# Gate and up as seven half-depth products over two tiles (Strassen), with all K, V and Q projections first and the down and output projections at the end of each pair

## The edit

The two tiles of a pair and two of the 64 column blocks form a 2x2 block product whose depth is split in halves of eight 128-row blocks. Seven products of depth eight (W11, W22 and the sums S1, S2, S5, S6, S7 of weight quarters, against seven combinations of the activations) stand for eight. One unit is two column blocks of gate, or of up, for two tiles: 56 matmuls; there are 64 units in a pair and 2 pairs. For a unit GpSimd issues three casting loads of two quarters each and two loads that accumulate onto them, and subtracts W22 from W11. VectorE forms the four results from the products, in PSUM, in one shared sum in SBUF and in two buffers; half of the fused blocks go to HBM and come back.

K, V and Q of all tiles are projected first and stored in HBM, and the attention results too; attention of a pair's two tiles (32 heads in all) runs beside its gate and up, with the first half of a head's exponentials added by VectorE and the second by GpSimd. Down and output projection of both tiles end the pair. `ring` and `wab` (the weights of two units) lie on the same memory.

```diff
+        ring = [place("ring%d" % i, [128, DC, 128], BF16, a_ring + 4 * KB * i) for i in range(RING)]
+        wab = [place("wab%d" % i, [128, 7, HB, 128], BF16, a_ring + 14 * KB * i) for i in range(2)]
...
+        def load_unit(u, stage):
+            s, src = u % 2, (wud if u % 2 else wgd)[u // 2]
+            free, ready = w_free[s], w_ready[s]
+            if stage == 0:
+                for k, lo_, first in ((1, WS5, src[:, 0:4:2]), (2, WS6, src[:, 0:2]), (0, W11, src[:, 0:4:3])):
+                    wait("g", free[k])
+                    ready[k] = dma("g", l_w[s][k], lambda g, a=lo_, f=first: g.dma_start(wab[s][:, a:a + 2], f))
+            elif stage == 1:
+                for k, lo_, second in ((1, WS5, src[:, 1:4:2]), (2, WS6, src[:, 2:4])):
+                    wait("g", ready[k])
+                    ready[k] = dma("g", l_w[s][k], lambda g, a=lo_, f=second: g.dma_start(
+                        wab[s][:, a:a + 2], f, accum_op=ALU.add))
+            else:
+                wait("g", ready[0], free[3])
+                ready[3] = op("g", lambda g: g.tensor_sub(wab[s][:, WS1], wab[s][:, W11], wab[s][:, W22]))
...
+                wait("v", squared, cs_loaded[t], rp_free[r])
+                op("v", lambda v: v.tensor_mul(rpa[r][:], bank[:], cos_sb[t][:]))
+                op("v", lambda v: v.tensor_mul(rpb[r][0:64, :], bank[64:128, :], sin_sb[t][0:64, :]))
+                freed = op("v", lambda v: v.tensor_mul(rpb[r][64:128, :], bank[0:64, :], sin_sb[t][64:128, :]))
+                bank_free[b] = (squared, freed)
+                wait("g", freed, st_free[r])
+                rp_free[r] = op("g", lambda g: g.tensor_add(kst[r][:], rpa[r][:], rpb[r][:]))
+                wait("y", rp_free[r])
+                st_free[r] = dma("y", l_kst[r], lambda y: y.dma_start(dst, kst[r][:]))
...
+            sums = [(XP1, xn[0], 0, xn[1], HB, ALU.add), (XM3, xn[1], 0, xn[1], HB, ALU.subtract),
+                    (XM4, xn[0], HB, xn[0], 0, ALU.subtract), (XP6, xn[0], 0, xn[1], 0, ALU.add),
+                    (XP7, xn[0], HB, xn[1], HB, ALU.add)]
+            for h in range(H):
+                for t in range(NT):
+                    done = rotated(G + h, t, qscr[h, t], qmaxs[:, h % G, h // G, t:t + 1])
+                proj.release(G + h, done)
+                if h == 0:
+                    xop_ready.append(op("s", lambda s: s.activation(X[:, X11], xn[0][:, 0:HB, :], AF.Copy)))
+                    xop_ready.append(op("s", lambda s: s.activation(X[:, X22], xn[1][:, HB:DC, :], AF.Copy)))
+                if h % 2 and sums:
+                    slot, one, d1, two, d2, how = sums.pop(0)
+                    xop_ready.append(op("v", lambda v, s=slot, a=one, i=d1, b=two, k=d2, f=how: v.tensor_tensor(
+                        X[:, s], a[:, i:i + HB, :], b[:, k:k + HB, :], f)))
+                if h >= 13:
+                    w_free[0] = [proj.used[16]] * 4
+                    load_unit(0, h - 13)
...
+        def gate_up(p, pair_ready):
+            wait("t", *pair_ready)
+            X, U, m2, cb = xop[p], usum[p], m2c[p], cbuf[p]
+            th_ready = [None] * 4
+            m2_free, u_last = [None], [None]
+            cb_free, cb_turn = [None, None], [0]
+            later = []
+            def product(u, slot, piece, x, bank, start, stop, needs):
+                w = wab[u % 2]
+                wait("t", w_ready[u % 2][piece], *needs)
+                for d in range(HB - 1):
+                    mm(ps_f[bank][:], w[:, slot, d, :], X[:, x, d, :], start and d == 0, False)
+                    yield
+                done = mm_last(ps_f[bank][:], w[:, slot, HB - 1, :], X[:, x, HB - 1, :], False, stop)
+                while later:
+                    later.pop(0)()
+                return done
...
+            def result(u, k, src, ready, freed):
+                ic, up = 2 * (u // 2) + k // 2, u % 2
+                if not up:
+                    wait("s", ready, th_free[k])
+                    tanh = op("s", lambda s: s.activation(
+                        th[k][:], src, AF.Tanh, scale=sgh[:, ic:ic + 1]))
+                    def close():
+                        wait("v", ready, tanh)
+                        th_ready[k] = op("v", lambda v: v.scalar_tensor_tensor(
+                            th[k][:], th[k][:], 1.0, src, ALU.add, ALU.mult))
+                        freed(th_ready[k])
+                    later.append(close)
+                    return
+                wait("v", ready, th_ready[k])
+                if k % 2 == 0:
+                    dst = fuse_a[p][:, ic, :]
+                else:
+                    b = fst_turn[0] % 2
+                    fst_turn[0] += 1
+                    wait("v", fst_free[b])
+                    dst = fst[b][:]
+                th_free[k] = op("v", lambda v: v.scalar_tensor_tensor(
+                    dst, src, sgu[:, ic:ic + 1], th[k][:], ALU.mult, ALU.mult))
+                if k % 2 == 0:
+                    fuse_ready[ic] = th_free[k]
+                else:
+                    wait("y", th_free[k])
+                    stored[b] = fst_free[b] = dma("y", l_fst[b], lambda y: y.dma_start(fscr[p, :, ic, :], fst[b][:]))
+                freed(th_free[k])
+            def buffered(u, k, bank, sign, done):
+                i = cb_turn[0] % 2
+                cb_turn[0] += 1
+                wait("v", done, u_last[0], cb_free[i])
+                c = op("v", lambda v: v.tensor_tensor(cb[i][:], ps_f[bank][:], U[:], sign))
+                f_free[bank] = [c]
+                def freed(tok):
+                    cb_free[i] = tok
+                result(u, k, cb[i][:], c, freed)
+            def in_bank(u, k, bank, done):
+                def freed(tok):
+                    f_free[bank] = [on_u(lambda v: v.tensor_sub(U[:], U[:], ps_f[bank][:]))]
+                result(u, k, ps_f[bank][:], done, freed)
+            for u in range(IC):
+                B, A, C, Dk = roles
+                free = w_free[u % 2]
+                more = u + 1 < IC
+                if more:
+                    load_unit(u + 1, 0)
+                done = yield from product(u, WS2, 1, X11, B, True, False, f_free[B])
+                wait("s", done, m2_free[0])
+                copied = op("s", lambda s, b=B: s.activation(m2[:], ps_f[b][:], AF.Copy))
+                yield
+                done = yield from product(u, W11, 0, XM3, A, True, False, f_free[A])
+                wait("v", done, copied)
+                m3_read = m2_free[0] = on_u(lambda v, a=A: v.tensor_add(U[:], m2[:], ps_f[a][:]))
+                if more:
+                    load_unit(u + 1, 1)
+                yield
+                done = yield from product(u, WS1, 3, XP1, C, True, True, f_free[C])
+                free[3] = done
+                wait("v", done)
+                m1_read = on_u(lambda v, c=C: v.tensor_add(U[:], U[:], ps_f[c][:]))
+                yield
+                done = yield from product(u, WS6, 2, XP6, Dk, True, True, f_free[Dk])
+                buffered(u, 3, Dk, ALU.subtract, done)
+                if more:
+                    load_unit(u + 1, 2)
+                yield
+                done = yield from product(u, W22, 0, XM4, B, False, True, [copied])
+                free[0] = done
+                in_bank(u, 2, B, done)
+                yield
+                done = yield from product(u, WS5, 1, X22, A, False, True, [m3_read])
+                free[1] = done
+                in_bank(u, 1, A, done)
+                yield
+                done = yield from product(u, WS7, 2, XP7, C, True, True, [m1_read])
+                free[2] = done
+                buffered(u, 0, C, ALU.add, done)
+                roles[:] = [Dk, B, A, C]
+                yield
+            while later:
+                later.pop(0)()
+            gate_up_done[0] = done
...
+                wait("v", c["v"], c["g"])
+                f = acc2_free[0] = op("v", lambda v: v.tensor_add(acc[:], acc[:], acc2[:]))
+                wait("v", f)
+                f = op("v", lambda v: v.tensor_add(acc[:, 0:TS], acc[:, 0:TS], acc[:, TS:]))
+                wait("v", f, rb_free[0])
+                f = op("v", lambda v: v.tensor_copy(hi[:], acc[:, 0:TS]))
+                wait("v", f)
+                c["parts"] = op("v", lambda v: v.tensor_sub(lo[:], acc[:, 0:TS], hi[:]))
...
+                    if i % 4:
+                        eng, dst = ("v", acc) if i < 4 else ("g", acc2)
+                        wait(eng, e, first_e if i % 4 == 1 else summed[eng])
+                        if i == 5:
+                            wait("g", acc2_free[0])
+                        one = expT[:, (k + 3) % 4, :] if i % 4 == 1 else dst[:]
+                        summed[eng] = op(eng, lambda x, d=dst, o=one, kk=k: x.tensor_add(d[:], o, expT[:, kk, :]))
...
+        for p in range(NP):
+            fuse_ready = [None] * IC
+            att_steps = attention(p)
+            next(att_steps)
+            n_mm = n_step = 0
+            for _ in gate_up(p, pair_ready):
```

(212 more changed lines are left out.)

627 lines of the change are left out of this document (280 added, 347 removed).

## What the kernel has to compute

```python
xn = _layernorm(x)                                        # no affine part
Q = xn @ W_q                                              # 16 heads of 128
K = xn @ W_k;  V = xn @ W_v                               # 4 heads of 128, tiled: head h uses h % 4
Qr, Kr = rope(Q), rope(K)
weights = softmax(einsum('bhqd,bhkd->bhqk', Qr, Kr) / HEAD_DIM ** 0.5)
attn = einsum('bhqk,bhkd->bhqd', weights, V) @ W_o
gate = silu((xn @ w_gate.int8) * s_gate)                  # 2048 -> 8192
up = (xn @ w_up.int8) * s_up                              # 2048 -> 8192
ffn = ((gate * up) @ w_down.int8) * s_down                # 8192 -> 2048
out = x + attn + ffn                                      # attention and FFN both read xn
```

## Where the time went without the edit

| | before |
|---|---|
| median of 3 runs | 3809.27 us |
| the profiled execution's own time | 3806.17 us |
| its span on the core of the profile | 3801.5 us |
| spans of the eight cores | 3781.3 to 3802.9 us |
| granted TensorE clock, die 0 / die 1 | 0.990 / 0.997 |
| share of the span busy: VectorE, ScalarE, GpSimd | 44%, 25%, 13% |
| DMA, mean over the span | 143 GB/s |

### Profiler output for the unedited kernel

The page is one execution under the profiler, slowest core; times in us unless marked ns, Lnnn a source line. Parts: engine busy times, 40 slices in busy tenths (PEclk is TensorE's granted clock), DMA queues, the critical chain, the costliest instruction groups (busy, mean ns, idle before and its releaser), DMA issues.

```text
span 3801.5 us, 45334 instructions; the slowest of 8 cores (3781.3 to 3802.9 us)
## 1 busy us (share of the span) xinstructions
PE 3728.2 (98%) x17014; PEld 1700.8 (45%) x17360; DVE 1678.3 (44%) x1994; ACT 946.7 (25%) x987; POOL 478.7 (13%) x909
## 2 busy tenths in 40 slices
PE   6999999999999999999999999999999999999999
PEld 3444444444444444444444444444444444444444
DVE  4446666650025555662014555664002555665100
ACT  5313333330003333330002333332001333333000
POOL 1001111111111111111111111111111111111111
PEclk9889999999999999999999999999999999999999
DMA  8614343446654443436664344435665443443664
GB/s 281 163 34 120 119 117 111 122 147 186 181 169 125 123 122 117 128 122 198 179 183 137 124 122 122 122 122 172 183 179 160 127 122 122 122 122 122 180 180 138
DMA packets 165956, 544.15 MB, mean 143 GB/s; under 512 B 17648, under 2 KB 29936, under 8 KB 163568
## 3 DMA queue, kind: packets, MB, share of 16 engines
q0 software_dynamic: 129888, 474.05, 43.1%
q1 hardware_dynamic: 35856, 67.19, 5.3%
HBM read 388.11 MB, written 23.07 MB: 108 GB/s over the span
## 4 chain that ended last, share of the span: by engine, by line
PE 95%; ACT 1%; DVE 1%; issue 1%; DMA 1%; DVEq 0%; ACTq 0%; SPq 0%
PE ps_f L88 69%; PE ps_q L88 6%; PE ps_f L92 5%; PE ps_s L88 4%; PE ps_av L88 4%; PE ps_s L92 3%; PE ps_av L92 3%; DVE st L242 1%; DMA x_t<-x_nat 1%; PE ps_m L92 1%; ACT expT L498 1%; PE ps_q L92 0%; ACT xn_tm L266 0%; PE ps_m L88 0%; ACT L251 0%
## 5 line engine op out<-in xcount | busy, mean ns | idle before, releaser
L88 PE MATMUL ps_f<-xn,ring 128*128 128x512 bf16 x7517 | 1738.9, 381 | 10.3 <-ACT xn L287 1.6
L88 PEld LDWEIGHTS ps_f<-xn,ring 128*128 128x128 bf16 x7680 | 753.8, 98 | 912.7 <-issue 26.7
L88 PE MATMUL ps_f<-fuse,ring 128*128 128x512 bf16 x3760 | 863.3, 379 | 3.8
L498 ACT ACTIVATE expT<-ps_s,bias_h,isq_sb 128x1024 bf16<-128x1024 f32 x512 | 616.8, 1205 | 954.1 <-PE ps_s L92 714.7
L88 PEld LDWEIGHTS ps_f<-fuse,ring 128*128 128x128 bf16 x3840 | 375.7, 98 | 453.1
L517 DVE TENSOR_TENSOR acc<-acc,expT 128x1024 f32<-128x1024 f32 x384 | 469.5, 1223 | 184.1 <-ACT expT L498 183.7
L649 DVE SCALAR_TENSOR_TENSOR out_sb<-ps_f,sd_sb,xT_sb 128x512 f32<-128x512 f32 x64 | 48.1, 751 | 960.0 <-PE ps_f L92 902.6
L316 DVE SCALAR_TENSOR_TENSOR th<-th,ps_f 128x512 f32<-128x512 f32 x256 | 175.5, 686 | 463.0 <-ACT th L313 463.0
L313 ACT ACTIVATE th<-ps_f,sgh 128x512 f32<-128x512 f32 x256 | 176.0, 687 | 570.1 <-PE ps_f L92 542.5
L196 POOL DMA_DIRECT2D ring<-wg x256 | 135.9, 531 | 1078.0 <-PE ps_av L92 657.6
L394 ACT ACTIVATE sqb<-ps_q 128x512 bf16<-128x512 f32 x72 | 43.0, 597 | 871.9 <-PE ps_q L92 871.9
(11 more groups left out here) (74 smaller groups left out, 1752.6 us busy)
## 6 DMA issues: line engine op xcount, KB each, us to landing
ring<-wg POOLq DMA_DIRECT2D x256, 512.0 KB, 3.5
ring<-wu POOLq DMA_DIRECT2D x256, 512.0 KB, 3.5
ring<-wd POOLq DMA_DIRECT2D x256, 512.0 KB, 3.6
ring<-wq POOLq DMA_DIRECT2D x64, 512.0 KB, 5.0
ring<-wo POOLq DMA_DIRECT2D x64, 512.0 KB, 5.1
x_t<-x_nat SPq DMA_DIRECT2D x16, 1024.0 KB, 8.6
xT_sb<-xT SPq DMA_DIRECT2D x64, 256.0 KB, 3.3
outT<-out_sb SPq DMA_DIRECT2D x64, 256.0 KB, 3.0
```

The costliest lines, as they stand in the source:

```text
L88: streams["t"].append(lambda t, o=out, l=lhsT, r=rhs, a=start, z=stop: t.matmul(o, l, r, start=a, stop=z, skip_group_check=True))
L498: e = op("s", lambda s: s.activation(expT[:, 2 * i:2 * i + 2, :], ps_s[:], AF.Exp, bias=bias_h[h % 2][:], scale=isq_sb[:]))
```

## On the chip

Slower: a run takes 1.8% more time than it did.

The changed kernel took 3874.97 us (median of 4 runs, 3858.49 to 4361.51) against 3808.43 us; the ratio is 1.0176, with a 95% interval of 1.0111 to 1.0241. It is slower by about 1.8%; the forecast was 3645 us, in a range of 3590 to 3790.

What follows compares the result with a forecast made beforehand. The prediction took TensorE, busy 98% of the span, to bound the kernel: 3809 us less 220 for matmuls plus about 30 on the path gives 3620; with 25 of small waits, 3645 us, range 3590 to 3790.

Steps and rivals of the forecast that it cites:

- The saving: Gate and up: seven products for eight remove 1024 of 8192 matmuls at 0.215 us each, 220 us less.
- small waits beside the path: Gate and up units: TensorE waits little for VectorE before a bank comes due, 0.2 us for each of 128 units, 25 us.
- 78% busy: VectorE in gate and up: 12.3 us of work in a unit of 15.7 us, expected to cause only small waits.
- The rival named in the forecast: Gate and up: GpSimd or accumulating DMA falls behind TensorE, 290 us more, about 3910 us; slower by over 2% given 0.12.
- the 0.75 that was allowed: DMA engines' share in gate and up, at 159 GB/s, with accumulating pieces taken at twice a plain one's cost.
- The front: Before gate and up: projections placed in front, with layer norm on VectorE, add 10 to 20 us on the path.
- the change of stage: Start of gate and up: the second pair's first unit and the start of the first add some 5 to 10 us.
- the sum: Whole kernel: time before, less the saved matmuls, plus about 30 us added on the path: 3809 - 220 + 30 = 3620.
- exposed refill of the ring: End of each pair's gate and up: ring refilled only after the last product, one exposed load of about 5 us.

## Looking back

### Why the prediction was wrong

The main cause: in the two gate and up stages VectorE answers late, and TensorE loses there 239 us beyond its matmuls' own time, more than the 220 us that 1024 missing matmuls save. VectorE is late because GpSimd's new arithmetic holds it, on top of its new work, and its lateness also reaches the scores, through a tanh that stands ahead of the exponentials on ScalarE. With GpSimd's arithmetic replaced by fills, and those tanh taken from a tile that doesn't wait for VectorE, the stages fell from 1119 and 1127 us to 1026 and 1024 us, so that 196 of the 239 us went, and the kernel from 1.0176 to 0.9699 of the time before. Either change alone gave about half: the fills 53 and 61 us in the two stages, the tanh 61 us in the second, the one at the same granted clock (0.99).

- **The saving was right.** The forecast took off 1024 matmuls at 0.215 us. The trace after has 16336 weight loads for 17360.
- **The step that failed: small waits beside the path, 0.2 us a unit, 25 us.** Measured were 239 us, 1.9 us a unit. The forecast took VectorE at 12.3 us of work in a unit of 15.7 us, and several products' time before a bank comes due, and concluded that little would wait. The work was about right: 751 us a stage, 11.7 us a unit, where GpSimd only filled. Three things were missing, the first two shown by runs, the third by comparing them.
  - *Holding.* VectorE's operations with both inputs in SBUF wait for a GpSimd subtraction or addition under way: of 60 operations `th<-th,cbuf` that began beside one, 59 ended only after it. Between 700 and 1300 us this line took 1665 ns on average (1500 over the whole span), and 689 ns once GpSimd only filled. Operations with one input in PSUM were not held: 89 of `cbuf<-ps_f,usum` began beside GpSimd's arithmetic and took 690 ns, for 684 ns where they met none. That is 881 us of VectorE for 751, in each stage. The forecast saw the arithmetic move to GpSimd and counted it as taken off VectorE.
  - *The order on ScalarE.* Two of four gate results take their tanh from a buffer that VectorE fills, and the exponential behind that tanh waits with it. With the tanh alone made independent, the 90.5 us that the scores waited for exponentials went to nothing, and the kernel to 0.9918. With the fills alone they fell to 58.1 us, and the kernel to 0.9896.
  - *Slack by the mean.* 78% busy was taken for room enough, and the share says little: with VectorE 69 to 73% busy a stage ran 102 us over its matmuls (a copy in place of the 3.35 us reciprocal, the kernel at 1.0086), 62 (fills alone), 50 (no shared sum, the kernel at 0.9816) or 22 (fills and independent tanh). What counts is when the answer comes: a bank has to be answered within a few products. Work alone is not the limit, since the last of these has the full work, at 73%.

The Trainium skill, page "SBUF — State Buffer", section "Who interferes with whom", states that a VectorE instruction with two SBUF inputs contends with a GpSimd instruction that reads SBUF, and not with one that only writes it. The traces agree: 1665 ns beside GpSimd's subtractions and additions, 689 ns beside its fills.

- **The rival named in the forecast, GpSimd or the accumulating loads falling behind at 18 us a unit, came near the time and missed the cause.** A unit took 17.5 us (1119/64). But TensorE waited 8.4 us in all for weights, and with GpSimd still 557 of 1066 us busy, on fills and the same loads, the stage lost about half its excess. GpSimd did harm by what it reads while it runs, not by being late. The DMA engines stood at a share of 0.65 at 168 GB/s, below the 0.75 that was allowed.
- **The front was too small a term.** It was put at 10 to 20 us for the projections in front and 5 to 10 for the change of stage; the first 1874 matmuls ended 50 us later than before on the profiled core, and the eight cores began gate and up between 477 and 497 us, where the kernel before was as far at 427 to 447. Between 60 and 300 us TensorE was busy 195 us at a granted clock of 0.78, against 227 us at 0.85. In the front its listed waits are 53 us for steps of the layer norm and its transposes, on ScalarE and VectorE, and 33 us for squares and maxima of rotated blocks, against 40 us for layer norm before. Which of these engines sets the pace was not tried.
- **The projections at the end of a pair lost 37 us**, which the sum did not have, beside the 5 and 6 us of exposed refill of the ring, which it had. After the first refill pause of 5.2 us, and again after one of 3.8 us, TensorE ran 15 matmuls in 6.31 us, 0.42 us each, at a granted clock of 0.53, about the lower of its two levels (1.2 of 2.4 GHz), and later weight loads come late while 2 MB blocks of fused results are fetched. This was not tried either.

### What to carry to other kernels

Work moved from VectorE to GpSimd is not off VectorE when VectorE's operations read two SBUF tiles meanwhile: price such a move by the held operations, and prefer one operand in PSUM (here 690 ns beside GpSimd's arithmetic, where the operations with both in SBUF took 2.36 us). Ask of each in-order engine what stands behind a wait: a wait that is harmless for its own result can delay the one thing (here the exponential) that the bottleneck needs next. And when matmuls are saved at the cost of replies that must come within a few products, the mean busy share of the replying engine says little; look at when each reply comes. All six runs replace or leave out a part of the arithmetic, so none is a kernel to use; a complete kernel with both changes was not tried.

### What was not expected of the hardware

GpSimd's operation with two inputs took about as long for bf16 as for f32: 2289 ns for 128x1024 bf16 (`wab<-wab`), 2233 ns for 128x1024 f32 (`acc<-acc,expT`; the shortest took 2111 and 2114 ns), where VectorE takes 1223 ns for the latter when not held. Issuing an accumulating load took GpSimd 1.00 us, a casting load of the same size 0.69 us, but the accumulation itself was never what a product waited for beyond a pair's first units.
